# Linear attention: features of 512 tokens from four 32-row groups, state products in column halves, loop written out

## The edit

- The order of the units: a batch of four tiles for one set of 8 heads (two pairs from each quarter of `omega`), then the same four tiles for the other set. There are 16 sets of four units.
- Features are made for 512 tokens at once. Four matmuls of 32 rows each, in the four row groups of the array, each write a whole bank. Two such calls (keys, queries) serve four units.
- The clip below moves from VectorE to GpSimd, the copy of the turned-out output `o_t` from VectorE to ScalarE.
- The state starts anew with a copy at the first tile of a set; the product of state and query is left out there, and the turned key features and the state product are left out at the last tile of a set.
- The state product is written as 8 matmuls with 64 weight columns each, in the two column halves, in place of 4 with 128; its two heads' useful parts land on the right partitions, so one VectorE addition serves them.
- `products(n + 1)` and the transposes are issued ahead; the output and its transpose share one region of one bank.
- The stage is written out on all engines, without a hardware loop. Buffers of the stage are laid out anew.

```diff
+        def unit_of(n):
+
+            s, t = divmod(n, TB)
+            return s, s // HALF, s % HALF, t
+
+        def clipped_in(n):
+
+            s, _, _, t = unit_of(n)
+            f = 2 * s + (4, 2, 3, 3)[t - 3]
+            return [(f, c) for c in ((2, 3) if t in (0, 2) else (0, 1))] if f < 2 * SETS else []
+
+        def turned_in(n):
+
+            if n < 1 or unit_of(n - 1)[2] == 0:
+                return None
+            _, b, _, t = unit_of(n - 1)
+            return b * TB + t
+
+        def states(n):
+
+            s, _, _, t = unit_of(n)
+            return s * (TB - 1) + min(t + 1, TB - 1)
+
+        early_clips = [(f, c) for f in range(2) for c in range(HP)] + [(2, 0), (2, 1)]
+        o_bank = bank[7][:, 0:2 * P]
+        st_new, att_out, wo_out = bank[4][:, 0:HP * 9], bank[4][:, P:2 * P], bank[4][:, 2 * P:3 * P]
...
+            def clip_below(f, c):
+                s, is_q = divmod(f, 2)
+                pool.wait_ge(exp_done, f * HP + c + 1)
+                if is_q:
+                    nc.gpsimd.tensor_scalar(qf[:, s % HALF, c], qf[:, s % HALF, c], EXP_LOW, wfeat, ALU.max, ALU.mult).then_inc(qw_ready, 1)
+                else:
+                    nc.gpsimd.tensor_scalar(kf[:, s % HALF, c], kf[:, s % HALF, c], EXP_LOW, None, ALU.max).then_inc(kf_ready, 1)
 
             pool.wait_ge(v_saved, NB)
             pool.wait_ge(su_dve, SU_STEPS)
-            set_v(0)
-            with pool.Fori(1, NT) as i:
-                pool.wait_ge(st_done, i * 2)
-                set_v(i)
+            for t in range(TB):
+                set_v(t)
+            for f, c in early_clips:
+                clip_below(f, c)
+            for n in range(AUNITS):
+                s, b, j, t = unit_of(n)
+                for f, c in clipped_in(n):
+                    clip_below(f, c)
+                if j == 1 and b + 1 < NB:
+                    pool.wait_ge(o2_done, n + 1)
+                    set_v((b + 1) * TB + t)
...
-            def exps(u, j):
-                for n, f in enumerate((kf, qf)):
-                    act.wait_ge(min_done, 2 * u + (n + 1))
-                    nc.scalar.activation(f[:, j], f[:, j], ACT.Exp, bias=neg_s).then_inc(exp_done, 1)
-
-            def a2_tile(i, first, last):
-                for j in range(HALF):
-                    u = i * HALF + j
-                    act.wait_ge(kT_done, u + 1)
-                    nc.scalar.activation(kf_tok[:, j].rearrange("p a b -> p (a b)"), bank[2][:],
-                                         ACT.Copy).then_inc(kT_ready, 1)
-                    if j == 0 and not first:
-                        project(i - 1)
-                    if j == 0 or not last:
-                        exps(u + 1, 1 - j)
-
-            def project(i):
+            def feature_exp(f, c):
+                s, is_q = divmod(f, 2)
+                act.wait_ge(min_done, f * HP + c + 1)
+                e = (kf, qf)[is_q][:, s % HALF, c]
+                nc.scalar.activation(e, e, ACT.Exp, bias=neg_s).then_inc(exp_done, 1)
+
+            def save_kT(n):
+                if unit_of(n)[3] == TB - 1:
+                    return
+                act.wait_ge(kT_done, states(n))
+                nc.scalar.activation(kf_tok[:, n % 2].rearrange("p a b -> p (a b)"), bank[4][:],
+                                     ACT.Copy).then_inc(kT_ready, 1)
+
+            def save_o(n):
+                act.wait_ge(oT_done, n + 1)
+                if n:
+                    act.wait_ge(o2_done, n)
+                nc.scalar.activation(o_t, o_bank, ACT.Copy).then_inc(oT_ready, 1)
+
+            def save_att(i):
                 act.wait_ge(attT_done, i + 1)
-                nc.scalar.activation(att_t[:], bank[6][:, 0:P], ACT.Copy).then_inc(attT_ready, 1)
+                nc.scalar.activation(att_t, att_out, ACT.Copy).then_inc(attT_ready, 1)
 
             act.wait_ge(su_dve, SU_STEPS)
             act.wait_ge(su_sin, 3)
             act.wait_ge(v_saved, NB)
-            exps(0, 0)
-            a2_tile(0, True, False)
-            with act.Fori(1, NT - 1) as i:
-                a2_tile(i, False, False)
-            a2_tile(NT - 1, False, True)
-            project(NT - 1)
+            for f, c in early_clips:
+                feature_exp(f, c)
+            save_kT(0)
+            for n in range(AUNITS):
+                clips = clipped_in(n)
+                for f, c in clips[:1]:
+                    feature_exp(f, c)
+                if turned_in(n) is not None:
+                    save_att(turned_in(n))
+                save_o(n)
+                if n + 1 < AUNITS:
+                    save_kT(n + 1)
+                for f, c in clips[1:]:
+                    feature_exp(f, c)
+            save_att(NT - 1)
...
-            def feats(i, j):
-                for n, src in enumerate((slab_k, slab_q)):
-                    for c in range(HP):
-                        p = j * HP + c
-                        m = mm(bank[n][:, c * P:(c + 1) * P], omega_bd[:, p * P:(p + 1) * P],
-                               src[:, bass.ds(i * P, P)])
-                    m.then_inc(feat_done, 1)
-
-            def a2_tile(i, first, last):
-                for j in range(HALF):
-                    u = i * HALF + j
-                    pe.wait_ge(kf_ready, u + 1)
-                    for c in range(HP):
-                        m = nc.tensor.transpose(bank[2][:, c * P:(c + 1) * P], kf[:, j, c, :], ident)
-                    m.then_inc(kT_done, 1)
-                    pe.wait_ge(qw_ready, u + 1)
-                    for c in range(HP):
-                        for par in range(2):
-                            rs = slice(64 * par, 64 * par + 64)
-                            m = mm(bank[3 + par][:, c * P:(c + 1) * P], kf[rs, j, c, :], qf[rs, j, c, :])
-                            if c == HP - 1:
-                                m.then_inc(aw_done, 1)
-                    if j == 0 and not first:
-                        turn_att(i - 1)
-                    if j == 0:
-                        feats(i, 1)
-                    elif not last:
-                        feats(i + 1, 0)
-
-                    pe.wait_ge(v_set, i + 1)
-                    pe.wait_ge(st_ready, u + 1)
-                    pe.wait_ge(aw_ready, 2 * u + 2)
-                    wait_apart(pe, att_ready, u + 1)
+            def features(f):
+
+                s, is_q = divmod(f, 2)
+                if f:
+                    pe.wait_ge(min_done, f * HP)
+                for c in range(HP):
+                    rs = slice(32 * c, 32 * c + 32)
+                    p = HALF * c + s % HALF
+                    mm(bank[c][:], omega_bd[rs, p * P:(p + 1) * P],
+                       (slab_k, slab_q)[is_q][rs, s // HALF * SEQ:(s // HALF + 1) * SEQ]).then_inc(feat_done, 1)
+
+            def turn_k(n):
+
+                s, _, j, t = unit_of(n)
+                if t == TB - 1:
+                    return
+                pe.wait_ge(kf_ready, s * HP + HP)
+                if n:
+                    pe.wait_ge(kT_ready, states(n - 1))
+                    pe.wait_ge(st_ready, states(n - 1))
+                    if turned_in(n - 1) is not None:
+                        pe.wait_ge(x1_link, turned_in(n - 1) + 1)
+                for c in range(HP):
+                    m = nc.tensor.transpose(bank[4][:, c * P:(c + 1) * P], kf[:, j, c, t * P:(t + 1) * P], ident)
+                m.then_inc(kT_done, 1)
+
+            def products(n):
+
+                s, _, j, t = unit_of(n)
+                if t == 0:
+                    pe.wait_ge(kf_ready, s * HP + HP)
+                    pe.wait_ge(qw_ready, s * HP + HP)
+                if n:
+                    pe.wait_ge(aw_ready, 2 * n)
+                for c in range(HP):
+                    for par in range(2):
+                        rs = slice(64 * par, 64 * par + 64)
+                        m = mm(bank[5 + par][:, c * P:(c + 1) * P], kf[rs, j, c, t * P:(t + 1) * P], qf[rs, j, c, t * P:(t + 1) * P])
+                        if c == HP - 1:
+                            m.then_inc(aw_done, 1)
+
+            def values(n):
+
+                s, b, j, t = unit_of(n)
+                if n:
+                    pe.wait_ge(att_ready, n)
+                if t:
+                    pe.wait_ge(st_ready, states(n - 1))
                     for slot in range(2):
                         for g in range(4):
-                            h = slot * 4 + g
-                            c, par = divmod(h, 2)
+                            c, par = divmod(slot * 4 + g, 2)
                             rs = slice(64 * par, 64 * par + 64)
-                            mm(bank[5][32 * g:32 * g + 32, slot * P:(slot + 1) * P], state[rs, j * HP + c, :],
-                               qf[rs, j, c, :], start=slot == 0, stop=False, skip_group_check=True)
-                    for slot in range(2):
-                        for g in range(4):
-                            h = slot * 4 + g
-                            c, par = divmod(h, 2)
```

(254 more changed lines are left out.)

22 lines of the change are left out of this document (10 added, 12 removed).

## The program it belongs to

```python
def _features(x, omega, quad_nodes, quad_weights):
    xn = x / max(norm(x), 1e-12)
    proj = einsum('bhtd,rhdm->rbhtm', xn, omega)
    arg = clip(proj * sqrt(2 s) - s, -20, 20)          # s = quad_nodes
    return exp(arg) / sqrt(32) * sqrt(quad_weights)     # 2 x 32 features
...
kv_cur = cumsum(k_ch[f] * v_ch[d]) + kv_state           # over all earlier tokens
k_cur = cumsum(k_ch) + k_state
out = einsum(q_ch, kv_cur) / maximum(einsum(q_ch, k_cur), 1e-6)
x = x + ga * (out @ Wout + bout)
```

## Where the time went without the edit

| what | value |
|---|---|
| median of 3 runs | 1780.48 us |
| profiled execution, its span | 1782.71 us, 1780.5 us |
| busy over the whole span | PE 80%, PEld 60%, DVE 64%, ACT 50%, POOL 35% |
| first and last clip above (L1245) | 127.1 us and 513.3 us |
| granted TensorE clock, 200 to 500 us | 1.00 |
| busy of 40 us from 200 us | PE 40.00, DVE 34.83, ACT 13.95, POOL 0.89 us |
| DMA share, 100 to 200 us | 1.01 |
| POOL tensor_tensor, 128x512 f32 (L456) | 1285 ns each |
| chain that ended last, by engine | PE 66%, DVE 13%, POOL 9%, issue 8% |

### One profiled run, no edit

The page is one execution under the profiler, slowest core; times in us unless marked ns, Lnnn a source line. Parts: engine busy times, 40 slices in busy tenths (PEclk is TensorE's granted clock), DMA queues, the critical chain, the costliest instruction groups (busy, mean ns, idle before and its releaser), DMA issues.

```text
span 1780.5 us, 35778 instructions
## 1 busy us (share of the span) xinstructions
PE 1425.6 (80%) x12292; PEld 1076.3 (60%) x12292; DVE 1142.2 (64%) x3198; ACT 889.4 (50%) x2123; POOL 619.9 (35%) x566
## 2 busy tenths in 40 slices
PE   5879999999971589999999999999999742776650
PEld 2448888888851356666666666666666532565550
DVE  7658888888878466666666666666666453333325
ACT  3443333333332377777777777777777553112220
POOL 0210000000011344444444444444344147747774
PEclk7779999999985699999999999999999955898885
DMA  9999900000000112121121211212121001158756
GB/s 342 409 409 407 138 0 0 0 0 0 0 36 0 36 37 49 38 47 46 39 49 37 48 40 45 49 37 49 37 48 42 11 26 53 53 161 229 213 159 203
DMA packets 104582, 161.13 MB, mean 90 GB/s; under 512 B 17008, under 2 KB 66704, under 8 KB 104336
## 3 DMA queue, kind: packets, MB, share of 16 engines
q1 hardware_dynamic: 88080, 136.43, 26.0%
q0 software_dynamic: 7168, 14.79, 2.4%
q10 hardware_dynamic: 9216, 8.43, 1.7%
HBM read 42.60 MB, written 87.65 MB: 73 GB/s over the span
## 4 chain that ended last, share of the span: by engine, by line
PE 66%; DVE 13%; POOL 9%; issue 8%; ACT 2%; DMA 1%; DVEq 0%; SPq 0%; ACTq 0%; POOLq 0%
PE bank L739 50%; PE pt_banks L739 6%; POOL y_rows L492 6%; PE pt_banks L925 6%; DVE mod_store L1353 3%; POOL x_rows L480 3%; DVE slab_q L1339 2%; PE bank L795 2%; PE pt_banks L839 1%; DVE low L1353 1%; DVE hrow L1179 1%; DVE hrow L1174 1%; DVE sq_qkn L1326 0%; PE pt_banks L846 0%; DVE stats L1155 0%
## 5 line engine op out<-in xcount | busy, mean ns | idle before, releaser
L456 POOL TENSOR_TENSOR slab_k<-slab_q 128x512 f32<-128x512 f32 x128 | 164.4, 1285 | 328.6 <-DVE slab_q L1339 328.6
L1353 DVE CUSTOM_DVE_ANT_0 slab_q<-bank,const 128x128 f32<-128x128 f32 (+2 forms) x384 | 181.7, 511 | 136.9 <-PE bank L739 136.9
L620 ACT ACTIVATE slab_v<-pt_banks 128x256 f32<-128x256 f32 (+3 forms) x256 | 180.6, 705 | 175.4 <-PE pt_banks L925 172.7
L615 ACT ACTIVATE slab_q<-slab_q,low 128x128 f32<-128x128 f32 (+2 forms) x384 | 218.3, 571 | 1.9 <-DVE low L1353 1.9
L739 PE MATMUL bank<-k_hl,q_hl 64*128 64x256 f32 (+2 forms) x1152 | 154.4, 374 | 59.1 <-DVE low L1353 56.6
L739 PEld LDWEIGHTS bank<-k_hl,q_hl 64*128 64x128 f32 x1152 | 89.5, 188 | 113.1 <-DVE low L1353 85.5
L925 PE MATMUL pt_banks<-const,slab_q 128*128 128x128 f32 x1024 | 153.3, 283 | 4.3 <-ACT slab_v L620 4.3
L1339 DVE TENSOR_TENSOR slab_q<-slab_k,rope 128x1024 f32<-128x1024 f32 x128 | 153.6, 1201 | 1.7 <-DMA slab_k<-slab_k 1.5
L739 PE MATMUL bank<-slab_v,mod_store 128*64 128x512 f32 (+3 forms) x1024 | 148.7, 432 | 0.1
L429 POOL COPY v_one<-slab_v 128x128 f32 (+1 forms) x32 | 9.4, 295 | 383.8 <-PE bank L739 378.0
L492 POOL DMA_INDIRECT y_rows<-slab_v,slab_q x128 | 122.7, 958 | 55.9 <-issue 38.1
(11 more groups left out here) (284 smaller groups left out, 3171.5 us busy)
## 6 DMA issues: line engine op xcount, KB each, us to landing
x_rows<-slab_x SPq DMA_DIRECT2D x5, 13000.0 KB, 80.4
slab_k<-slab_k SPq DMA_DIRECT2D x256, 128.0 KB, 2.4
slab_q<-x_rows SPq DMA_DIRECT2D x128, 65.0 KB
w_in<-w_rows ACTq DMA_DIRECT2D x64, 128.5 KB
w_in<-w_rows SPq DMA_DIRECT2D x64, 128.5 KB
w_rows<-in_w SPq DMA_DIRECT2D x2, 2048.0 KB, 58.4
picks<-y_rows SPq DMA_DIRECT2D x4, 768.0 KB, 5.0
slab_x<-y_rows SPq DMA_DIRECT2D x4, 768.0 KB, 6.6
```

The costliest lines, as they stand in the source:

```text
L456: nc.gpsimd.tensor_tensor((q_rot, k_rot)[which][:, u % 2, :], part[:, 2 * which, :], part[:, 2 * which + 1, :], ALU.add).then_inc((q_ready ...
L615: nc.scalar.activation(pr, pr, ACT.Exp, bias=low[:, t, h:h + 1], scale=-1.0, accum_out=rsum[:, u % 2, t, h:h + 1]).then_inc(p_exp, 1)
L620: nc.scalar.activation(pt[:, :, 0:t + 1, t * P:(t + 1) * P], pt_banks[:, :, 0:(t + 1) * P].rearrange("p h (k q) -> p h k q", q=P), ACT.Cop ...
L1353: v.tensor_tensor_reduce(out=prob[t][:, h, :], in0=bank[3 + h][:, 0:n], in1=mask_b[:, SEQ - n:SEQ], scale=1.0, scalar=3e38, op0=ALU.add, o ...
```

## Forecast, written ahead of the run

The prediction took a coupled TensorE-VectorE loop to bound the stage: 282 us for 64 units, some 8 us of fill and about 1 us at each of 15 borders, about 305 in place of 392; 1780 - 87 = 1693 us, range 1662 to 1730.

## Timing with the edit

Slower: a run takes 1.6% more time than it did.

The change makes the kernel slower. Its median is 1808.17 us (4 runs, 1801.3 to 1818.28) against 1779.27 us before (4 runs), a ratio of 1.0162 with a 95% interval of 1.0106 to 1.0218. Forecast were 1693 us, and a range of 1662 to 1730.

The account below looks back on a forecast made before the run.

Parts of the forecast that it names:

- A gain in the stage reaches the end whole: Rest of the kernel follows the changed stage in sequence, so its gain, 392 to about 305 us, should reach the end.
- The four row groups run side by side: Features calls on TensorE: four matmuls with 512 columns cost about 0.9 us, two calls serve four units, 0.45 us a unit.
- The loop of TensorE and VectorE: Values to next values through one output region, in the changed stage: about 4.4 us a unit with handovers, 282 us for 64.
- At each of 15 borders: Between sets, last query features pass ScalarE and GpSimd (1.3 us for such a size) before products start: about 1 us each.
- The fill of the first set: Start of the changed stage: the first set fills for some 8 us.
- The slower side: Changed stage: row groups run serially (80 us in all), instruction stream fetched too slowly (another 30 us): near 1803 us; slower 0.06.
- the 305 forecast: The whole changed stage: about 305 us in place of 392.

## Looking back

### Why the prediction was wrong

The main cause of the slowdown is that the last query features of every set of four units come late from GpSimd, and that TensorE's clock halves behind the wait. With GpSimd's clip of the queries cut to 8 of 512 columns, and no other change, the kernel took 1725.0 us; as changed it took 1808.2 us, and the kernel before took 1779 to 1785 beside them. Spare matmuls in the waits, with GpSimd's work whole, gave 1771.8 us. In the stage, delay and low clock together cost 94 us, about half of it each when the waits are filled first.

- *A gain in the stage reaches the end whole, since the rest follows in sequence.* Right. The stage became 30.8 us longer, the profiled span 35.9 us. In the other runs the changes of the two differ by 2 to 12 us.
- *The four row groups run side by side, a call costs about 0.9 us.* Right in its mechanism: four 32-row matmuls of 512 columns took 1.14 us at full clock (1.07 us from the call's start to the next instruction's). Before, the same features took 2.25 us for each of four units. The term was too small all the same. The prediction's own pace of 139 ns for a record of 128 columns gives 8 x 139 = 1.11 us for 512 columns (four times the columns, two records to a matmul); no row gives 0.9. Above all it left out that a call may start only when VectorE has emptied the four banks of the call before. TensorE waited 0.4 to 1.4 us for that in most calls, over 3 in the first two waits, 33.6 us in the stage. So features cost about 1.1 us a unit, not 0.45.
- *The loop of TensorE and VectorE takes about 4.4 us a unit.* Too short. With neither GpSimd's delay nor a low clock, two sets took 39.7 us, 4.96 us a unit; in 64 units that is 36 us more. With the clips cut and no spare matmuls, the waits for the feature banks, the first two left out, came to 26 us, so they are likely most of it. No run took them away, by a second set of banks for instance, so this share is read and not tested. The direction held: that kernel took 1728.6 us, 3.4% less than before the change.
- *At each of 15 borders the last query features pass ScalarE and GpSimd, 1.3 us, about 1 us of wait.* This step failed. It counted one clip, as if the others were long done, with the time of another GpSimd instruction (a tensor_tensor, 1285 ns). A query clip took 2.00 us, a key clip 1.49 us, and the four query clips of a set come through within two units of TensorE's work, 8 us in a row. They ended at 326.43 us, when TensorE had been ready since 323.87. At full clock, with the waits filled, GpSimd's clips cost the stage 45.9 us (385.6 with them, 339.7 without). Some 38 of these fell at the borders (44.8 against 39.7 us for two sets), about 5 of them the spare matmuls' own, where the prediction had 15.
- *The fill of the first set takes 8 us.* In large part the same error: the first products began 19.7 us behind the first feature matmul (126.8 and 146.5 us), the last 7.7 of them in plain wait for GpSimd. With its clips cut to 8 columns it was still 10.7 us (120.9 to 131.6), 6.4 of them waits for the feature banks.
- *Missing altogether: the clock.* The sum took every TensorE time at the 1.00 that the profile before shows, where the engine never stood still. After, its granted clock was 0.81, and 0.52 for the 9.5 us behind a 2.65 us gap, in which 16 records of products took 2.08 us in place of 1.16. Filling the waits with useless matmuls raised it to 0.99 and took 48.4 us off the stage (434.0 to 385.6), with GpSimd's delay still there. With the clips cut and the waits left open, filling them gave only 10.7 us or less, so most of the low clock came from GpSimd's delay. The Trainium skill, TensorE: Matmul & The Clock Gate, section "HAM oscillation — how this bites in real kernels", describes this: waits between bursts send the engine back to half clock, and the next burst pays for it. The trace agrees, though what is awaited here is GpSimd and not a transfer as in the page's example.
- *The slower side: row groups one after another, and a slow instruction stream, near 1803 us.* The time was close, for the wrong reasons. The groups are concurrent. The stream is not what held TensorE up: the same stream without GpSimd's work had 1.9 us of such gaps before its products in place of 29.7. A small part may be its own. At 192.7 and 208.5 us, while the DMA engines were nearly fully busy (share 0.96 from 186 to 200 us), TensorE stopped twice in the middle of a group of state products, for 2.72 and 1.12 us, with nothing that the profile names as awaited; gaps with nothing named came between 183 and 217 us in other runs too, of up to 4.0 us. That they are fetches was not tested.

The miss divides so. Delay and clock together are 434.0 - 339.7 = 94.3 us. The stage without both was 339.7 us. Its marks lie 11 us further apart than those of the forecast (before the change 403.2 us against 392), so it compares as 329 with the 305 forecast, 24 us more for the longer loop and fill. That makes 118 us in the stage, for a miss of 1808 - 1693 = 115 us in the kernel.

### What to carry to other kernels

Work that is moved to a slower engine to relieve a busy one is priced by its own time there and by its place: ask how many of its pieces must pass in a row before the next engine may start, since here 8 us of query clips every four units cost a whole gain although GpSimd was idle 44% of the time. The granted clock was 1.00 where TensorE never stood still, and 0.81, 0.92 and 0.96 in runs whose gaps stayed open; so when a change opens gaps, price the matmuls behind them at half clock too. A wait called "issue" may be another engine's: compare the time when it ends with the last instructions of every producer. Here 29.7 us under that name shrank to 1.9 when GpSimd's clips were cut to 8 columns.

### What was not expected of the hardware

- A one-input GpSimd `tensor_scalar` on 128x512 float32 took 1486 ns with one operation (a maximum with a constant) and 1994 ns with two (a product with one value per partition as well), where VectorE took 418 and 480 ns for the same instructions: 3.6 and 4.2 times. The Trainium skill, GPSIMD Engine Reference, section "Engine selection", puts elementwise work on VectorE, gives about 2 times for two inputs and calls one input roughly line rate. For one input the trace does not agree: 3.6 and 4.2 times, and the measurement decides.
- Matmuls that compute nothing, in waits that exist anyway, raised the granted clock and made the kernel 2% faster (1808.2 to 1771.8 us, each beside its own runs of before: 1.0162 and 0.9927).
- A state product in two column halves, 16 records with 64 weight columns and 9 columns moved, took 0.64 us at full clock, where 8 records with 128 weight columns and 18 moved had taken 1.07: six tenths of the time with twice the matmuls.
- The clips above and masks on VectorE took nearly the same time (804 and 684 ns) whether GpSimd worked for 56% of the stretch or, with its clips cut to 8 columns, for 14% (805 and 685 ns there).
